# A recommendation tower on one core: feature columns turned by twos, W1 prepared in six steps, four late features of the last tile apart

## The edit

Features are reordered, small tables first, gathered ones last. `S` is laid out so that two feature columns of a duo lie together; one transpose turns both onto 128 partitions. The pair list is laid out anew (`FIRST_BLOCKS`, `LAST_BLOCKS`): a first split of four 128x128 transposes gives two of the three row blocks, a second one, of four products with a stacked identity, the third. The first columns, the last columns, the first split and the second split of a duo each have a hot chunk after them. W1's rounding and splitting, one block at `h == 2` before, is spread over six hot chunks (the sixth clears `U`). In the last tile the last four gathered features are left out of the grams; their products are made in one `late` fill after their own turn, and the first layer begins (`first` steps) before the last columns are turned.

```diff
+    W1_AT = [(1, c) for c in (4, 5, 6, 7, 8, 9)]
+    LATE = 4
-    COLUMNS = [range(c, min(c + 4, F)) for c in range(1, F, 4)]
-    BLOCKS = [range(1, 3), range(3, 5)] + COLUMNS[1:]
+    TWOS = (F - 1) // 2
+    EARLY = TWOS - LATE // 2
+    COLUMNS = [range(t, min(t + 4, EARLY)) for t in range(0, EARLY, 4)] + [range(EARLY, TWOS)]
+    FIRST_BLOCKS = [(0, 1), (1, 2), (2, 4), (4, 5), (6, 8), (8, 10), (10, 11)]
+    LAST_BLOCKS = [(11, 13), (5, 6)]
     ...
         if h == TILES:
-            rest = parts(DUOS - 2)[M1:]
-            return (rest[:1] + grams[:2] + rest[1:2] + grams[2:] + rest[2:] + columns(DUOS - 1) +
-                    splits(DUOS - 1) + parts(DUOS - 1))
+            d, turned = DUOS - 1, columns(DUOS - 1)
+            return (grams[:2] + parts(d - 1)[-1:] + grams[2:] + turned[:-1] + [("T", T_GROUPS - 1)] +
+                    splits(d)[:1] + [("late", d)] + firsts(d)[:1] + turned[-1:] + firsts(d)[1:2] + splits(d)[1:] +
+                    firsts(d)[2:] + parts(d))
     ...
         elif d:
-            turned = columns(d - 1) + splits(d - 1)
-            after = spread(left, (parts(d - 2)[M1:] if d >= 2 else []) + turned)
+            turned = [columns(d - 1)[0:2], columns(d - 1)[2:], splits(d - 1)[0:1], splits(d - 1)[1:]]
+            among = [left[-4:-3], left[-3:-2], left[-2:-1], left[-1:]]
+            after = spread(left[:-4], parts(d - 2)[M1:]) if d >= 2 else left[:-4]
+            for steps_, hot in zip(turned, among):
+                after = after + steps_ + hot
     ...
+        if h == TILES - 1:
+            return spread(turns[:-2], steps + after) + parts(d - 1)[M1:-1] + turns[-2:-1]
     ...
-        S = sb("S", [P, F - 1, 2, DUO_J], f32)
+        S = sb("S", [P, 2, F - 1, DUO_J], f32)
     ...
+            def late_fill(d):
+                g, tile, many = LATE_FILL, 2 * d + 1, PAIR * LATE
+                wait_out(pe, ("T", T_GROUPS - 1))
+                pe.wait_ge(G_out[g % 2], g // 2)
+                for j in range(TILE_J):
+                    for q in range(GROUP // PAIR):
+                        two = ET[:, tile % ET_RING, j, q].rearrange("p f s -> p (f s)")
+                        gram = nc.tensor.matmul(psG[g % 2][q * LANE:q * LANE + M, j * many:(j + 1) * many],
+                                                two[:, 0:M], two[:, PAIR * F - many:], start=True, stop=True)
     ...
-                for i, c in enumerate(COLUMNS[b]):
-                    turned = nc.tensor.transpose(bank[0:DUO_J, i * P:i * P + MT], S[0:MT, c - 1, d % 2, :],
-                                                 ident[0:MT, 0:MT])
+                for i, t in enumerate(COLUMNS[b]):
+                    two = S[0:MT, d % 2, 2 * t:2 * t + 2, :].rearrange("p f j -> p (f j)")
+                    turned = nc.tensor.transpose(bank[:, i * P:i * P + MT], two, ident[0:MT, 0:MT])
     ...
-            def turn_pairs(d, kp):
-                if kp == 0:
-                    last = {}
-                    for b in range(len(COLUMNS)):
-                        bank, used, _ = PLACE["C", d, b]
-                        last[bank] = used + 1
-                    for bank, count in last.items():
-                        pe.wait_ge(bank_out[bank], count)
+            def turn_pairs(d, i):
+                last = {}
+                for b in range(len(COLUMNS))[:-1] if i == 0 else range(len(COLUMNS))[-1:]:
+                    bank, used, _ = PLACE["C", d, b]
+                    last[bank] = used + 1
+                for bank, count in last.items():
+                    pe.wait_ge(bank_out[bank], count)
     ...
                 for v in range(GROUP):
-                    turned = nc.tensor.transpose(bank[:, v * DUO_J:(v + 1) * DUO_J],
-                                                 U[0:DUO_J, v, kp * P:(kp + 1) * P], ident[0:DUO_J, 0:DUO_J])
+                    if i == 0:
+                        turned = nc.tensor.transpose(bank[:, v * P:(v + 1) * P], U[:, v, 0:P], ident[:, :])
+                        continue
+                    turned = nc.tensor.matmul(bank[:, v * DUO_J:(v + 1) * DUO_J], U[:, v, P:], stacked[:, :],
+                                              start=True, stop=True)
     ...
-                if h == 2:
-                    split_W1()
     ...
+                        if step[1:] == W1_AT[0]:
+                            add_dense_weights()
+                        elif step[1:] == W1_AT[2]:
+                            split_pair_weights()
+                        elif step[1:] == W1_AT[4]:
+                            split_dense_weights()
+                        elif step[1:] == W1_AT[5]:
+                            clear_U()
```

More of the change, by code:

```diff
@@ L64, in dlrm_program @@
     FILL_LAST = [max(c for c in range(CHUNKS) if CHUNK_LIST[c][0] // 2 == i) for i in range(HOT_FILLS)]
+    W1_AT = [(1, c) for c in (4, 5, 6, 7, 8, 9)]
     FIRST = -(-2 * NG // 4) * 4
+    LATE = 4
     KP = 3
     PAIRS = KP * P
-    COLUMNS = [range(c, min(c + 4, F)) for c in range(1, F, 4)]
-    BLOCKS = [range(1, 3), range(3, 5)] + COLUMNS[1:]
-    block_base, rows_so_far = {}, 0
[L75 to L78, removed]
+    TWOS = (F - 1) // 2
[3 more added lines that the diff above has]
+    LAST_BLOCKS = [(11, 13), (5, 6)]
+    block_base, rows_so_far = {}, 0
+    for low, high in FIRST_BLOCKS:
+        block_base[low, high] = rows_so_far
+        rows_so_far += (high - low) * 2 * high
+    assert rows_so_far <= P
+    rows_so_far = P
+    for low, high in LAST_BLOCKS:
+        block_base[low, high] = rows_so_far
+        rows_so_far += (high - low) * 2 * high
+    assert rows_so_far == P + P // 2
     def columns(d):
@@ L83, in splits, with firsts @@
     def splits(d):
-        return [("split", d, kp) for kp in range(KP)]
+        return [("split", d, i) for i in range(2)]
     def parts(d):
         return [("part", d, p) for p in range(PARTS)]
+    def firsts(d):
+        return [("first", d, p) for p in range(M1)]
     HALVES = range(2 * DUOS + 1)
@@ L145, in place_fills @@
         for i, step in enumerate(STEPS):
-            if step[0] == "gram" or (step[0] == "hot" and step[2] not in FILL_FIRST):
+            if step[0] in ("gram", "late") or step in places or (step[0] == "hot" and step[2] not in FILL_FIRST):
                 continue
+            if step[0] == "first":
+                step = ("part", *step[1:])
             bank = min(range(BANKS), key=lambda x: ended[x])
@@ L165, in gram_number @@
         return d * G_FILLS + i
+    LATE_FILL = DUOS * G_FILLS
     def chunk_number(d, c):
@@ L285, in load_next_oidx, with gram_columns @@
             load_oidx(queue, n)
+        def gram_columns(d, i):
+            return F - 1 - LATE if d == DUOS - 1 and i >= TILE_FILLS else F - 1
         block = ctx.enter_context(nc.Block())
@@ L390, in wait_ET @@
                 last = {}
-                for fill in ([("T", n) for n in range(tile * NG // 4, ((tile + 1) * NG - 1) // 4 + 1)] +
+                groups = range(tile * NG // 4, min(((tile + 1) * NG - 1) // 4 + 1, T_GROUPS - 1))
+                for fill in ([("T", n) for n in groups] +
                              [("hot", tile // 2, c) for c in FILL_FIRST]):
@@ L407, in gram_fill @@
                         two = ET[:, tile % ET_RING, j, q].rearrange("p f s -> p (f s)")
-                        gram = nc.tensor.matmul(psG[g % 2][q * LANE:q * LANE + M, a * M:(a + 1) * M],
-                                                two[:, 0:M], two[:, PAIR:], start=True, stop=True)
+                        gram = nc.tensor.matmul(psG[g % 2][q * LANE:q * LANE + many, a * many:(a + 1) * many],
+                                                two[:, 0:many], two[:, PAIR:PAIR + many], start=True, stop=True)
+                gram.then_inc(G_full[g % 2], 1)
+            def late_fill(d):
[7 more added lines that the diff above has]
+                                                two[:, 0:M], two[:, PAIR * F - many:], start=True, stop=True)
                 gram.then_inc(G_full[g % 2], 1)
@@ L415, in turn_columns @@
                         pe.wait_ge(G_out[g % 2], g // 2 + 1)
+                if d == DUOS - 1 and b == len(COLUMNS) - 1:
+                    pe.wait_ge(G_out[LATE_FILL % 2], LATE_FILL // 2 + 1)
                 bank, full = wait_empty(pe, ("C", d, b))
[L417 to L419 removed]
+                for i, t in enumerate(COLUMNS[b]):
+                    two = S[0:MT, d % 2, 2 * t:2 * t + 2, :].rearrange("p f j -> p (f j)")
+                    turned = nc.tensor.transpose(bank[:, i * P:i * P + MT], two, ident[0:MT, 0:MT])
@@ L436, in perceptron_part @@
-            def perceptron_part(d, p):
-                bank, full = wait_empty(pe, ("part", d, p))
+            def turn_pairs(d, i):
[5 more added lines that the diff above has]
+                    pe.wait_ge(bank_out[bank], count)
+                bank, full = wait_empty(pe, ("split", d, i))
+                for v in range(GROUP):
+                    if i == 0:
[3 more added lines that the diff above has]
```

(136 more changed lines are left out.)

32 lines of the change are left out of this document (18 added, 14 removed).

## The computation

```python
# 2048 samples, 26 embedding tables (128 wide), one dense row of 128
combined = concat([dense[:, None, :], embeddings], axis=1)      # 27 features
inter = einsum('bfd,bgd->bfg', combined, combined)              # per sample 27 x 27
z = concat([dense, inter[:, iu, ju]], axis=1)                   # 351 pairs f < g
h = concat([z, dense], axis=1)
h = maximum(h @ W_top1 + b_top1, 0)                             # 607 -> 512
h = maximum(h @ W_top2 + b_top2, 0)                             # 512 -> 256
y = h @ W_top3                                                  # 256 -> 1
```

## The kernel as it stood

| what | value |
|---|---|
| time, median of 3 | 384.09 us (383.06 to 390.73) |
| profiled execution: its own time / its span | 384.33 / 382.5 us |
| TensorE matmul busy | 359.1 us (94% of the span) |
| VectorE / ScalarE / GpSimd busy | 247.4 / 138.4 / 264.8 us |
| chain that ended last, by engine | PE 78%, POOL 14%, issue 5% |
| PE busy from 76 to 120 us / from 252 to 296 us | 42.48 of 44 / 44.00 of 44 us |
| granted TensorE clock, mean | 0.996 |
| last four groups of gathered features: transposes start | 347.86, 350.14, 353.50, 355.36 us |

### One profiled run, no edit

One profiled execution on the slowest core, in us unless ns is written; L12 is line 12 of the kernel. 1 busy time (PEld: TensorE's weight loads), 2 busy tenths in 40 slices (PEclk: granted clock), 3 DMA queues, 4 the chain that ended last, 5 costly groups with the idle time before them and its releaser, 6 DMA issues.

```text
span 382.5 us, 10047 instructions
## 1 busy us (share of the span) xinstructions
PE 359.1 (94%) x4352; PEld 330.6 (86%) x4352; DVE 247.4 (65%) x312; ACT 138.4 (36%) x356; POOL 264.8 (69%) x280
## 2 busy tenths in 40 slices
PE   0888779989999999999999999999999999999987
PEld 0767678979998999899998999989998999989876
DVE  4999849776666766576675857578574966633231
ACT  2355225433233423353233432343333432335341
POOL 5788777777777777777777777777777777774000
PEclk9999989999999999999999999999999999999999
DMA  6997923343333332443333322333333432221000
GB/s 181 253 247 175 307 72 80 99 107 81 69 79 109 84 77 70 98 109 86 74 83 92 104 78 70 96 91 85 81 73 91 111 77 71 52 68 43 15 2 2
DMA packets 20133, 36.74 MB, mean 96 GB/s; under 512 B 6157, under 2 KB 9877, under 8 KB 20090
## 3 DMA queue, kind: packets, MB, share of 16 engines
q0 software_dynamic: 8704, 17.84, 18.2%
q10 hardware_dynamic: 6048, 9.18, 9.7%
q1 hardware_dynamic: 5338, 9.08, 9.1%
HBM read 36.07 MB, written 0.01 MB: 94 GB/s over the span
## 4 chain that ended last, share of the span: by engine, by line
PE 78%; POOL 14%; issue 5%; DMA 1%; ACT 0%; DVE 0%; ACTq 0%; POOLq 0%
PE psB L382 30%; POOL E L307 14%; PE psG L408 13%; PE psB L453 9%; PE psB L460 7%; PE psB L366 7%; PE psB L418 5%; PE psB L447 3%; PE psB L465 2%; PE psB L432 2%; DMA E<-tbl,gidx 1%; DMA gidx<-gather_idx 0%; DVE ZH L510 0%; ACT ET L553 0%; DVE h L528 0%
## 5 line engine op out<-in xcount | busy, mean ns | idle before, releaser
L307 POOL DMA_INDIRECT E<-tbl,gidx x272 | 264.0, 971 | 84.4 <-issue 82.3
L646 DVE TENSOR_TENSOR one_hot<-oidx,psR 125x1024 fp32r<-125x1024 int32 (+1 forms) x152 | 178.6, 1190 | 85.3 <-PE psB L382 81.3
L382 PE MATMUL psB<-one_hot,tab_hi 125*128 125x256 f32 x592 | 108.6, 305 | 11.1 <-ACT tab_hi L535 9.0
L382 PE MATMUL psB<-one_hot,tab_lo 125*128 125x256 f32 x592 | 97.0, 285 | 2.6 <-DVE tab_lo L651 2.2
L382 PEld LDWEIGHTS psB<-one_hot,tab_hi 125*128 125x128 f32 x592 | 81.7, 192 | 16.0 <-issue 9.3
L382 PEld LDWEIGHTS psB<-one_hot,tab_lo 125*128 125x128 f32 x592 | 82.1, 192 | 4.6 <-DVE tab_lo L651 4.6
L408 PE MATMUL psG<-ET 128*52 128x52 f32 x2048 | 62.3, 215 | 2.2 <-DVE S L669 0.9
L408 PEld LDWEIGHTS psG<-ET 128*52 128x52 f32 x2048 | 54.7, 128 | 10.8 <-issue 4.2
L553 ACT COPY ET<-psB 128x512 f32<-128x512 f32 (+3 forms) x80 | 44.7, 576 | 49.2 <-PE psB L366 49.2
L582 ACT COPY S<-psG 116x208 f32<-116x208 f32 x64 | 21.2, 333 | 70.8 <-PE psG L408 63.3
L366 PE MATMUL psB<-ident,E 128*128 128x128 f32 x272 | 42.4, 279 | 3.7 <-DMA E<-tbl,gidx 3.6
(11 more groups left out here) (46 smaller groups left out, 173.9 us busy)
## 6 DMA issues: line engine op xcount, KB each, us to landing
oidx<-hot_idx ACTq DMA_DIRECT2D x28, 256.0 KB
E<-tbl,gidx POOLq DMA_INDIRECT x272
ET<-tbl SPq DMA_DIRECT2D x3, 448.0 KB
oidx<-hot_idx SPq DMA_DIRECT2D x4, 256.0 KB
dense<-dense_pairs SPq DMA_DIRECT2D x8, 128.0 KB, 2.7
ZH<-tbl SPq DMA_DIRECT2D x2, 448.0 KB
S<-tbl SPq DMA_DIRECT2D x2, 448.0 KB
oidx<-hot_idx ACTq DMA_DIRECT2D x7, 128.0 KB
```

Source lines behind the costliest of these rows:

```text
L307: nc.gpsimd.indirect_dma_start(E[:, n % SLOTS, i, :], None, gathered[feature_and_tile(n, i)[0]], bass.IndirectOffsetOnAxis(ap=gidx[:, 4 * ...
L382: product = nc.tensor.matmul(bank[:, t % 2 * DUO:(t % 2 + 1) * DUO], tab[0:ROWS_P, TABLE_BASE[t] + k0 + i, :], one_hot[0:ROWS_P, m % RING, ...
L646: nc.vector.tensor_tensor(one_hot[0:ROWS_P, m % RING, 0:many], ids, rows, ALU.is_equal).then_inc(hot_full[m % RING], 1)
```

## Forecast, written ahead of the run

TensorE was taken to bound the kernel from about 77 us, gathers close behind. About 11.5 us saved over eight duos, less 1 us for the tail and 1 us for turns meeting gathers, gave 9.5 us less: 374.6 us, range 371 to 380.

## Measured

New time over old: 1.0139, so slower.

| | median | span of the profile shown | note |
|---|---|---|---|
| before | 384.5 us | 382.5 us | |
| after | 390.27 us (387.89 to 394.77) | 385.3 us | after/before 1.0139, interval 1.0112 to 1.0167 |

The change makes the kernel 1.4% slower. The profile shown of after is one whose execution took 387.17 us, with the full TensorE clock from beginning to end; in the timed executions the mean clock lay between 0.978 and 1.0 of full. At a mean clock of 1.0 the changed kernel took 387.2 to 388.3 us and the kernel before 382.7 to 385.2 us: about 4 of the 5.8 us are there at full clock, and the rest comes with the lower clock.

What follows compares the result with a forecast made beforehand.

Steps and rivals of the forecast that it cites:

- the sentence on the order: Steady part: chunks placed between columns and rows hide waits that hardly exist; counted as nothing.
- The columns: Each duo: 26 transposes taking 2.6 us become 13 of the same pace, taking 1.3 us.
- The turns of pairs: Each duo: twelve small turns (0.82 us) become eight with the same moving columns, 0.1 to 0.2 us less.
- The late features: Tail: late fill adds 64 small products, at most 1.7 us; early first products save 1.5 us; perhaps 1 us lost overall.
- The wait of the grams: Tail: the last grams must wait for the copy of the group before the last, about 1 us.
- W1: Splitting W1 in six steps hides waits that hardly exist in the steady part; counted as nothing.
- The gathers: GpSimd needs 42.5 us a duo; TensorE must wait away savings beyond about 1.4 us; 1 us set aside.
- The other side: VectorE's column copies come too late for pair turns, TensorE waits 1.4 us a duo, 384 us; within 2% had 0.3.
- the columns' and pairs' term: Column and pair turns together save 1.4 to 1.5 us a duo, about 11.5 us over eight duos.

## Review

### Why the prediction was wrong

The forecast was 374.6 us, 9.5 us less; measured were 390.27 us, 5.8 us more than the 384.5 us of before.

**The main cause.** The step that failed is the sentence on the order: placing chunks between columns and rows hides waits that hardly exist, "so I count nothing for them". The order did not fail to hide waits, it uncovered one. Behind the last hot chunk of a half, TensorE cannot begin the first gram of the odd tile until ScalarE has copied that chunk to `ET`, 0.75 to 1 us after the chunk's last weight load. Before, the turns of pairs (0.82 us) stood in that time and cost nearly nothing; the changed order puts them ahead of the chunk, and 0.75 or 0.97 us of idle time, by turns, appears in each of the steady duos, about 6 us in all. With that one chunk put back ahead of the second split, and all else as changed, the kernel took 385.0 us; the old kernel with nothing but the new order took 392.2 us instead of 384.5. The profile before showed next to no idle time there, and I took that for the absence of a wait; it was a wait that was filled.

**The columns.** The forecast that 13 turns of the same pace replace 26 and save 1.3 us a duo held: 1.39 us against 2.63. The turns of pairs were mis-sized: 0.1 to 0.2 us less was forecast, and the two splits took 1.34 us against 0.89, since each of the four products with the stacked identity runs as two instructions, and these eight took 0.11 us each, where the twelve turns of before took 0.07. Net 0.8 us a duo, not 1.4 to 1.5; with the chunk put back a duo took 43.3 us against 43.9 before, 0.6 less. Once the chunk is back ahead of them the products cost nothing more than transposes would, because they stand in the wait of 1 us: with the second split made of four transposes, on top of the chunk and the last half put back, the kernel took 381.9 us, no less than the 381.0 us without.

**The late features.** Forecast was "at most 1.7 us" for the late fill and a loss of 1 us at most in the tail. I priced its 64 products by two gram fills that the profile counts as 64, but that count is of instructions, two to a product: the late fill has 128, and took 3.2 us. It has 8 moving columns for 52 of a gram and still 24.8 ns an instruction (3.17 us by 128), against 25.5 ns (1.63 us by 64 in two gram fills): narrowing the moving side bought nearly nothing. The wait of the grams for the copy right ahead of them was forecast at 1 us and was 0.93 us; that the columns wait 0.93 us, where they had waited 0.44 us, was not foreseen. Together the tail was 4 us dearer than it had to be: with the chunk and also the last half put back, the kernel took 381.0 us, 4.0 us less than with the chunk alone.

**W1.** Counting nothing for it was right for this kernel: with W1 in one block again, beside the two things put back, the time was the same, 381.0 us. With W1 in one block TensorE was 2.3 us ahead at 114 us, and then waited 3.38 us for a gather.

**The gathers.** That they lie close behind, at 42.5 us a duo, was right, but the sum counted the saving in all eight duos and set only 1 us aside for meeting them. With the chunk and the last half put back TensorE waited 2.39 us for a gather at 77.5 us and 2.74 us at 122.9 us, where the kernel before had waited 0.26 us at the first of these turns and not at all at the second; behind the second wait the clock fell too (0.91 of full on average from 120 to 140 us). In that execution (382.5 us) TensorE reached the third layer of the second duo 2.5 us later than before (164.12 against 161.66 us): the first two duos gained nothing. From there on, at 43.3 us a duo, the gathers no longer held it up.

**The other side.** The way to no gain that was named (VectorE's copies of the columns come too late for the pair turns, 1.4 us a duo) was the wrong one: in the profile after the pair turns' matmuls wait for VectorE twice in all, 0.5 us together, and for ScalarE twice, 0.4 us. The wait that came is of the grams, on ScalarE.

In sum, by the medians and undone in this order: the order costs 5.3 us and the late features 4.0 (undoing the late features alone was not run); what is left, above all the columns by twos, gains 3.5 us against before (380.97 against 384.45). Between the 9.5 us less that were forecast and the 5.8 us more that were measured lie 15.3 us. The order is 5.3 of them and the late features 3.0, beyond the 1 us counted. The largest part, 7.0 us, is the columns' and pairs' term itself: 11.5 us less 1 us for the gathers was counted, and 3.5 us came. So the order and the late features turned a gain into a loss, but without either the forecast would still have been 6 us too low.

### What to carry to other kernels

A stretch without idle time is not a stretch without waits: when a change moves or shortens work, look what waits end behind it, and ask of each step in a fixed order what fills the time between a producer's last step and the first reader of its copy. Work that stands in such a gap is nearly free, so making it cheaper gains nothing and moving it away costs its whole length. And read a row's count as instructions: find how many one call in the code makes before a new call is priced by it.

### What the runs showed of the hardware

In these kernels an fp32 product on TensorE runs as two instructions, a transpose as one: a split of four transposes is x4 in the rows, four products with the stacked identity x8, and 64 late products x128.

In these rows the pace of small products followed the stationary side and not the moving one: 24.8 ns with 52 stationary and 8 moving columns (3.17 us by 128), 25.5 ns with 52 and 52 (1.63 us by 64), but 22.0 ns (1.41 us by 64) with 44 and 44. The Trainium skill, page "TensorE: Matmul & The Clock Gate", section "Wait — 56ns, not 53.3ns?", says that start-to-start never drops below about 25 ns however small the moving side is. The late fill agrees with it; the grams with 44 columns, at 22.0 ns, come out below it, and the measurement decides.

TensorE's clock can fall behind a wait for a gather. In the run with W1 in one block TensorE was busy 0.83 us of the 4 us before 122 us, and then had the clock at 0.62 of full for 4 us on average: at 0.50, the level of 1.2 GHz, from 122 to 125 us, and at 0.97, nearly all at 2.4 GHz, in the next microsecond; windows (us, busy time of each engine, granted clock, DMA share, GB/s):

```profile
118.00:122.00 4.00, 0.83 (x8) 0.61 (x6) 1.73 (x3) 0.77 (x4) 3.09 (x4) 0.96 0.49 130
122.00:126.00 4.00, 4.00 (x24) 4.00 (x23) 2.20 (x3) 1.57 (x4) 3.09 (x4) 0.62 0.20 52
126.00:130.00 4.00, 3.95 (x76) 3.64 (x77) 3.53 (x6) 1.15 (x4) 3.04 (x4) 1.00 0.42 118
```

The profile of after that is shown above has a wait of 2.4 us for a gather too (at 76.9 us), and no stretch at a lower clock. In another execution of the same kernel, which took 395.5 us, the wait at that place was 2.8 us, and the clock stood at 0.50 from 80 to 90 us.
